# The weight folds dealt into the first loop of a six-layer attention stack, loads in the order of need, whole-array weights for the rows of maxima

**Profile.** How to read it: one execution, slowest core, us unless ns; L and a number is a source line. 1 busy time by engine, 2 the same in 40 slices (tenths; PEclk the granted TensorE clock), 3 DMA queues, 4 the chain that set the end, 5 groups by cost and what they waited for, 6 DMA issues and landing times.

```text
span 3738.4 us, 56881 instructions
## 1 busy us (share of the span) xinstructions
PE 3608.7 (97%) x20560; PEld 1824.9 (49%) x20852; DVE 2373.9 (64%) x6039; ACT 2099.5 (56%) x2671; POOL 1139.4 (30%) x1051
## 2 busy tenths in 40 slices
PE   5999999999999999999999999999999999999998
PEld 3645645544564554544455555454446455455343
DVE  2775585655686577665577557667557855766556
ACT  0565565555655556565655555656564655655555
POOL 2432232222442233222253223222235323312232
PEclk8999999999999999999999999999999999999999
DMA  5311221122231231121232122112233212112111
GB/s 206 115 59 52 83 94 42 61 63 94 79 108 43 69 108 60 44 77 54 93 101 82 51 76 90 52 43 77 63 99 106 94 52 83 63 41 74 46 63 49
DMA packets 259255, 280.85 MB, mean 75 GB/s; under 512 B 24978, under 2 KB 251154, under 8 KB 255378
## 3 DMA queue, kind: packets, MB, share of 16 engines
q1 hardware_dynamic: 257444, 276.41, 22.5%
q10 hardware_dynamic: 1536, 0.79, 0.1%
HBM read 196.63 MB, written 79.69 MB: 74 GB/s over the span
## 4 chain that ended last, share of the span: by engine, by line
PE 87%; DVE 7%; ACT 2%; issue 1%; DMA 1%; POOL 1%; SPq 0%; ACTq 0%; DVEq 0%; POOLq 0%; another core or an unknown queue 0%
PE pv L667 15%; PE st L642 14%; PE mx L613 13%; PE mx L730 9%; PE mx L590 9%; PE st L694 9%; PE st L599 4%; PE mx L704 4%; DVE row_max L876 3%; PE mx L676 2%; PE mx L727 2%; PE st L740 1%; ACT probs L790 1%; DVE mx L879 1%; PE st L621 1%
## 5 line engine op out<-in xcount | busy, mean ns | idle before, releaser
L790 ACT ACTIVATE probs<-st 128x1024 f32<-128x1024 f32 (+1 forms) x1344 | 1262.7, 976 | 573.2 <-PE st L642 416.8
L876 DVE TENSOR_REDUCE row_max<-mx 128x1 bf16<-128x512 f32 x2048 | 1293.4, 685 | 384.5 <-PE mx L613 207.0
L956 POOL TENSOR_TENSOR qm<-q_high,own_rows 128x512 bf16<-128x512 bf16 x768 | 791.0, 1039 | 1752.8 <-PE mx L613 897.6
L613 PE MATMUL mx<-k_high,qm 128*128 128x512 bf16 (+3 forms) x2780 | 812.1, 341 | 32.2 <-DVE row_max L876 6.8
L642 PE MATMUL st<-q_packed,k_packed 97*128 97x512 bf16 (+2 forms) x3072 | 812.4, 343 | 10.3 <-ACT probs L790 1.9
L667 PE MATMUL pv<-probs,va 128*32 128x512 f32 (+2 forms) x6144 | 705.9, 531 | 7.6 <-DVE row_max L879 3.5
L613 PEld LDWEIGHTS mx<-k_high,qm 128*128 128x128 bf16 x3072 | 272.5, 97 | 524.9 <-issue 140.0
L879 DVE CUSTOM_DVE_ANT_0 mx<-mx,tab 128x192 f32<-128x192 f32 (+4 forms) x1024 | 400.1, 444 | 135.4 <-PE mx L613 130.3
L642 PEld LDWEIGHTS st<-q_packed,k_packed 97*128 97x128 bf16 (+1 forms) x3072 | 284.3, 98 | 349.9 <-ACT probs L790 89.6
L694 PE MATMUL st<-xT,w1s 128*128 128x512 f32 x768 | 340.6, 593 | 1.4 <-ACT probs L790 1.0
L901 DVE TENSOR_TENSOR y<-mx,row 128x256 f32<-128x256 f32 x224 | 93.8, 422 | 359.6 <-PE mx L730 353.2
(11 more groups left out here) (90 smaller groups left out, 3558.4 us busy)
## 6 DMA issues: line engine op xcount, KB each, us to landing
k_packed<-k_parts_dram SPq DMA_DIRECT2D x576, 128.0 KB, 2.7
q_packed<-q_parts_dram SPq DMA_DIRECT2D x576, 128.0 KB, 2.7
q_parts_dram<-q_low SPq DMA_DIRECT2D x96, 256.0 KB, 2.1
k_parts_dram<-k_low SPq DMA_DIRECT2D x96, 256.0 KB, 2.3
w1s<-w_dram SPq DMA_DIRECT2D x12, 1024.0 KB, 5.0
w2s<-w_dram SPq DMA_DIRECT2D x12, 1024.0 KB, 7.1
q_parts_dram<-q_high SPq DMA_DIRECT2D x48, 256.0 KB, 2.1
k_parts_dram<-k_high SPq DMA_DIRECT2D x48, 256.0 KB, 2.3
```

Of the source, the lines that this page charges most:

```text
L613: mm = pe.matmul(bank[:, 0:k1 - k0], qm[:, h % RING, i * P:(i + 1) * P], high["k"][s][:, t, k0:k1], start=True, stop=True)
L790: act.activation(dst[:, :, 0:w], held["scores", b, a, n, e][:, :, 0:w], ACT.Exp, scale=ATT_SCALE[a]) \
L876: ins = dve.tensor_reduce(top, scores, AX_X, ALU.max, negate=True)
L956: pool.tensor_tensor(qm[:, h % RING], high["q"][s][:, h // HT], own_rows[:, h % HT:h % HT + 1].to_broadcast([P, TOK]), ALU.mult) \
```

**Old kernel.**

| what | value |
|---|---|
| median of 3 runs | 3742.45 us (3741.68 to 3742.6) |
| profiled execution: its own time, its span | 3740.43 us, 3738.4 us |
| PE busy (share of the span) | 3608.7 us (97%) |
| DVE, ACT, POOL busy | 2373.9, 2099.5, 1139.4 us (64, 56, 30%) |
| the chain that ended last | PE 87%, DVE 7%, ACT 2%, issue, DMA and POOL 1% each |
| L546, 48 bias-column matmuls of the folds | 5.7 us |
| L621, 768 matmuls for rows of maxima | 74.0 us, 219 ns each; idle of the engine before them 4.0 us |
| L621, idle of the weight loads before them, put down to "issue" | 37.3 us, 89 times |
| first 40 us: bytes moved by DMA, first probs | 13.96 MB, at 100.01 us |

**Computes.**

```python
# for every attention a (0..5), with q from x and k, v from x or from the context
q = (xq @ wq + bq); k = (xk @ wk + bk); v = (xk @ wv + bv)      # 16 heads of 16
s = einsum('bhqd,bhkd->bhqk', q, k) * scale (+ bias, + mask)
x = layernorm(x + softmax(s) @ v @ wo + bo)
# attentions 2 and 3 (the second matrix of each pair folds into the first)
q = x @ sa_q_W.T + sa_q_b; q = einsum('bsd,hed->bhse', q, Wq) + bq     # k, v alike
# after attentions 1, 3 and 4
x = layernorm(x + gelu_or_silu(x @ W1 + b1) @ W2 + b2)
```

**Change tried.** The folds and bias rows become a fifth stream (digit 4) of the first loop. They use the mx banks, and their inputs lie in the tiles of the first feed-forward weights and in hid. The single wait for ten loads is replaced by one semaphore for each use: columns, tables, rows, each attention's matrices. The first input and the first attention's matrices are asked for right behind the columns; matrices of attentions 2 to 5 (all but the folded ones) and the first feed-forward weights are asked for in the first loop. row_max lies in another column order with 128 columns behind it, so that the L621 matmuls take 128x128 weights, of whose output rows the first four are used. All strings of MERGE are new. A memset of one row of packed k moves behind those that release ScalarE.

```diff
+def max_column(h, i):
+
+    return ((NG - 1 - h // GRP) * TT + i) * GRP + h % GRP
...
+def fold_stages():
+
+    for n in range(len(FOLDS)):
+        for t in range(KT):
+            yield "fold", 0, n, t
+        for t in range(KT):
+            yield "fold_bias", 0, n, t
+    yield "first_weights", 0
+    yield "spread", 0, 0
+    for n in range(len(BIASES)):
+        yield "bias_row", 0, n
+        if n + 1 < len(BIASES):
+            yield "spread", 0, n + 1
...
-    return [steps, maxima, between, context]
+    return [steps, maxima, between, context] + ([list(fold_stages())] if not j else [])
...
 MERGE = {
-    "first": "022001111011110110111110110111111111101110010101111010100111010111000111010010222222222220220222"
-           "0222002022220220200222202220222200",
...
+    "first": "022001141101110111001111444141110101111000111101101141110410111010111011011001141012222222222202"
+           "422444242444224244424244444220204042200242222402200422240220044000400",
...
-        row_max = [sb(f"row_max{s}", [P, TT, H], BF16) for s in range(SLOTS)]
+        row_max = [sb(f"row_max{s}", [P, TT * H + P], BF16) for s in range(SLOTS)]
...
+        flat_hid, flat_w1, flat_w2 = (t[:].rearrange("p k n -> p (k n)") for t in (hid, w1s, w2s))
+        fold_row = KT * D
+        fold_w = FF // D
+        ones = flat_hid[:, len(FOLDS) * fold_row:len(FOLDS) * fold_row + P]
+        bias_at = [[flat_hid[:, len(FOLDS) * fold_row + (1 + n * KT + k) * P:len(FOLDS) * fold_row + (2 + n * KT + k) * P]
+                    for k in range(KT)] for n in range(2)]
...
+        def fold_a(n):
+
+            return (flat_w1 if n < fold_w else flat_w2)[:, n % fold_w * fold_row:(n % fold_w + 1) * fold_row] \
+                .rearrange("p (k n) -> p k n", k=KT)
+
+        def fold_b(n):
+
+            return flat_hid[:, n * fold_row:(n + 1) * fold_row].rearrange("p (k n) -> p k n", k=KT)
...
-            sp.dma_start(fa, folds_a).then_inc(loaded, 16)
-            sp.dma_start(fb, folds_b).then_inc(loaded, 16)
-            sp.dma_start(col[:], cols).then_inc(loaded, 16)
-            sp.dma_start(row[:], rows).then_inc(loaded, 16)
-            sp.dma_start(tab[:], tables).then_inc(loaded, 16)
-            sp.dma_start(eye[:], eye32).then_inc(loaded, 16)
-            sp.dma_start(own_rows[:], head_rows).then_inc(loaded, 16)
-            sp.dma_start(packed["q"][MAXROW + 1:MAXROW + 1 + SLOPES], q_slopes).then_inc(loaded, 16)
-            sp.dma_start(packed["k"][MAXROW + 1:MAXROW + 1 + SLOPES], k_slopes).then_inc(loaded, 16)
-            sp.dma_start(sq[:].rearrange("p s k n -> p (s k n)"), squares).then_inc(loaded, 16)
...
-            load_weights(0)
-            sp.wait_ge(ready, 1)
...
+            def load_squares(a):
+
+                first = SQ.index(f"o{a}") if a in FOLDED else SQ.index(f"q{a}")
+                last = SQ.index(f"o{a}") + 1
+                sp.dma_start(sq[:, first:last].rearrange("p s k n -> p (s k n)"),
+                             squares[:, first * KT * D:last * KT * D]).then_inc(sq_in[a], 16)
+
+            def load_inputs(s):
+
                 sp.dma_start(xT[s][:], cols_of(x_cols, s)).then_inc(xT_in[s], 16)
+
+            def load_context(s):
+
                 sp.dma_start(cT[s][:], cols_of(c_cols, s)).then_inc(cT_in[s], 16)
-            load_weights(0)
-            sp.wait_ge(ready, 1)
+
+            sp.dma_start(col[:], cols).then_inc(cols_in, 16)
+            sp.dma_start(own_rows[:], head_rows).then_inc(cols_in, 16)
+            load_inputs(0)
+            load_squares(0)
+            sp.dma_start(tab[:], tables).then_inc(tabs_in, 16)
+            sp.dma_start(eye[:], eye32).then_inc(tabs_in, 16)
+            sp.dma_start(packed["q"][MAXROW + 1:MAXROW + 1 + SLOPES], q_slopes).then_inc(tabs_in, 16)
+            sp.dma_start(packed["k"][MAXROW + 1:MAXROW + 1 + SLOPES], k_slopes).then_inc(tabs_in, 16)
+            load_inputs(1)
+            sp.dma_start(flat_w1, folds_a[:, 0:fold_w * fold_row]).then_inc(folds_in, 16)
+            sp.dma_start(flat_w2[:, 0:(len(FOLDS) - fold_w) * fold_row], folds_a[:, fold_w * fold_row:]).then_inc(folds_in, 16)
+            sp.dma_start(flat_hid[:, 0:len(FOLDS) * fold_row], folds_b).then_inc(folds_in, 16)
+            sp.dma_start(row[:], rows).then_inc(row_in, 16)
+            load_context(0)
+            load_squares(1)
+            load_context(1)
...
+                elif kind == "first_weights":
+                    for a in range(2, 6):
+                        load_squares(a)
+                    sp.wait_ge(*mx_filled.past(("fold", len(FOLDS) - 1, KT - 1)))
+                    load_weights(0)
...
-            for j, name in enumerate(FOLDS):
...
+                if kind == "fold":
+                    n, t = stage[2:]
+                    if n == 0 and t == 0:
+                        pe.wait_ge(folds_in, 3 * 16)
+                    bank = held["fold", n, t] = mx_bank()
+                    for k in range(KT):
+                        mm = pe.matmul(bank[:, 0:D], fold_a(n)[:, k, t * P:(t + 1) * P], fold_b(n)[:, k, :],
+                                       start=(k == 0), stop=(k == KT - 1))
+                    mm.then_inc(*mx_filled.mark(("fold", n, t)))
+                elif kind == "fold_bias":
+                    n, t = stage[2:]
+                    bank = held["fold_bias", n, t] = mx_bank()
+                    for k in range(KT):
+                        mm = pe.matmul(bank[:, 0:1], fold_b(n)[:, k, t * P:(t + 1) * P], cv(f"in_{FOLDS[n]}")[:, k:k + 1],
+                                       start=(k == 0), stop=(k == KT - 1))
+                    mm.then_inc(*mx_filled.mark(("fold_bias", n, t)))
+                elif kind == "bias_row":
+                    n = stage[2]
+                    pe.wait_ge(sq_in[int(BIASES[n][1][1])], 16)
+                    pe.wait_ge(*row_step.past(("spread", n)))
+                    bank = held["bias_row", n] = mx_bank()
+                    for k in range(KT):
+                        mm = pe.matmul(bank[:, 0:D], bias_at[n % 2][k], sqw(BIASES[n][1])[:, k, :],
+                                       start=(k == 0), stop=(k == KT - 1))
+                    mm.then_inc(*mx_filled.mark(("bias_row", n)))
+                elif kind == "project":
                     a, m = stage[2:]
+                    if b < SLOTS and a in FOLDED:
+                        pe.wait_ge(*mx_drained.past(("bias_row", len(BIASES) - 1)))
+                    elif b < SLOTS:
+                        pe.wait_ge(sq_in[a], 16)
...
-                        mm = pe.matmul(pair[0:GRP, 0, i * P:(i + 1) * P], row_max[s][:, i, g * GRP:(g + 1) * GRP],
-                                       tb("eye"), start=True, stop=True)
+                        c = max_column(g * GRP, i)
+                        mm = pe.matmul(pair[:, 0, i * P:(i + 1) * P], row_max[s][:, c:c + P], tb("eye"), start=True, stop=True)
...
-            dve.wait_ge(loaded, 16 * N_LOADS)
-            dve.wait_ge(pool_ready, 1)
...
-            dve.drain().then_inc(ready, 1)
+            dve.wait_ge(cols_in, 2 * 16)
...
+                if kind == "fold":
+                    n, t = stage[2:]
+                    dve.wait_ge(*mx_filled.past(("fold", n, t)))
+                    dve.tensor_copy(sqw(FOLDS[n])[:, t, :], held["fold", n, t][:, 0:D]) \
+                        .then_inc(*mx_drained.mark(("fold", n, t)))
...
             for s in range(SLOTS):
                 nc.gpsimd.memset(va[s][:], 0.0)
-            pool.drain()
-            nc.gpsimd.memset(packed["k"][MAXROW:MAXROW + 1], 1.0)
+                nc.gpsimd.memset(row_max[s][:], 0.0)
             pool.drain()
             for s in range(SLOTS):
                 ins = nc.gpsimd.memset(va[s][:, :, 0:H * VCOL].rearrange("p i (h c) -> p i h c", c=VCOL)[:, :, :, HD:VCOL], 1.0)
             ins.then_inc(pool_ready, 1)
             pool.wait_ge(pool_ready, 2)
-            pool.wait_ge(ready, 1)
+            nc.gpsimd.memset(packed["k"][MAXROW:MAXROW + 1], 1.0).then_inc(pool_ready, 1)
+            pool.drain()
+            pool.wait_ge(pool_ready, 3)
+            pool.wait_ge(cols_in, 2 * 16)
```

More of the change, by code:

```diff
@@ L76 @@
 FOLDS = [f"{m}{a}" for a in (2, 3) for m in ("q", "k", "v")]
+FOLDED = (2, 3)
+BIASES = [(f"bv{a}", f"o{a}", f"bo{a}") for a in (0, 1, 2, 3, 5)]
 COLS = ([(f"bv{a}", KT) for a in range(6)]
@@ L219, in streams @@
             context += context_stages(*LOOPS[j + 1])
-    return [steps, maxima, between, context]
+    return [steps, maxima, between, context] + ([list(fold_stages())] if not j else [])
 MERGE = {
-    "first": "022001111011110110111110110111111111101110010101111010100111010111000111010010222222222220220222"
-           "0222002022220220200222202220222200",
-    "01": "113220011011101113001111121110110121110110011011222122011111122113211002110110110112010222222220"
-           "02222220202202002220022200020222202022002200220",
@@ L228 @@
[L228 to L240, removed]
@@ L241 @@
```

(112 more changed lines are left out.)

**Effect.** Change in run time: -1.7%.

The kernel after takes 3677.2 us (3676.84 to 3677.68, 4 runs) against 3742.24 us: a ratio of 0.9826, 95% interval 0.981 to 0.9841, or 65 us less. The prediction was 3699 us with 3676 to 3717; the gain was half as large again as forecast.

What follows compares the result with a forecast made beforehand. The prediction took TensorE, busy for 97% of the span, to bound the kernel. From 3742 us it took 30 for the start, 12 for the rows of maxima and 0 for the order: 3700, stated as 3699 us, 8 in 10 between 3676 and 3717.

Steps and rivals of the forecast that it cites:

- The start: Before the first loop: 59 us less waiting, minus 26 us of folds moved into the loop and 3 us of queued loads, net 30 us.
- the first projection at about 10 us: Start of the kernel: needing only 1.6 MB of loads, the first projection starts at about 10 us, not 69.0, taking 59 us away.
- PE work of about 26 us: First loop: fold matmuls, bias columns and bias rows are not saved but move into a PE-bound loop, costing perhaps 26 us.
- the 2 us that folds and bias rows were to save: Folds and bias rows: 28 us of PE time becomes perhaps 26, as the bias rows no longer alternate with VectorE.
- The packed loads that queue behind others: First loop: the first packed loads queue behind about 8 MB of other loads, put at 3 us lost.
- The price of a change between wide and narrow weights: TensorE matmuls: each change between whole-array and narrow weights costs about 0.09 us, as the weight load isn't overlapped.
- The rows of maxima worth 12 us in any order: L621 matmuls: wide weights in 192 groups should give back 10 to 20 us, less a few for wider weights; taken as 12.
- 89 entries into narrow weights: L621 weight loads: an unoverlapped entry into narrow weights shows 89 times, with as many exits; basis of the 10 to 20 us.
- The new order worth nothing: New order of the loops: can do little for a TensorE that hardly waits; taken as 0, with 10 us either way.

**Why the prediction was right in direction and short in size.**

**The start (forecast 30 us, measured 33.3 us): right, and the largest part of the 65 us.** The prediction had the first projection at about 10 us instead of 69.0; it came at 7.95. It had the folds return as PE work of about 26 us; they took 24.4 us, and the first loop, from its first projection to its last `sums`, grew from 63.3 to 91.4 us. The reason given for the 2 us that folds and bias rows were to save was wrong in kind: the bias rows fell from 9.3 to 5.4 us because before 16 of their 20 matmuls ran at a granted clock of 0.50, and after at 1.00. The packed loads that queue behind others were put at 3 us; TensorE stood for 5.3 us ahead of the first scores, where before it did not wait. With the loads, the dealt folds and the first loop's string alone, the kernel took 3708.18 us against 3741.48. Most of that is the wait for ten loads that went: with the folds again run by themselves ahead of the loop, but their inputs loaded first, the kernel took 3686.83 us against 3677.2, so dealing them in is worth at most 9.6 us.

**The price of a change between wide and narrow weights (forecast 0.09 us): right.** A 512-column bf16 matmul is followed by the next wide one after 0.215 us, and by one with narrow weights after 0.309. The kernel after with its rows of maxima by 128x4 weights made 216 more changes, at 0.096 us 20.7 us; it took 3698.65 us, 21.5 more. The Trainium skill, TensorEngine Tiling (Array Packing), Key Properties, says that changing the tiling mode drains TensorE; by that rule the trace agrees, at some 0.1 us each time.

**The rows of maxima worth 12 us in any order: wrong.** The step that failed was to read the 89 weight loads that waited on "issue" as 89 entries into narrow weights. With wide rows the count is the same, 89 times and 36.9 us (37.3 us before). By the load just before each, 45 of the 89 before the change stood between the four loads of one group, 23 behind a values matmul, whose weights are narrow anyway, and only 21 behind a wide one. In the old order 181 of the 192 groups stood beside values matmuls, and wide rows moved the time from 3708.18 to 3709.6 us, that is not at all. Only in the new order, where 108 of 192 groups stand between wide matmuls, are they worth 21.5 us.

**The new order worth nothing, as TensorE "hardly waits": wrong, and the larger miss.** The new strings are worth 32.4 us with wide rows (3709.6 to 3677.2 us) and 9.5 us with narrow ones (3708.18 to 3698.65 us). The main cause of the gain over the forecast, shown by runs for some 14 of these 32 us, is that the new strings space the row maxima, so that TensorE waits less for VectorE to free one of three mx banks: matmuls held up behind a row maximum cost 55.0 us with the old strings and 24.1 us with the new, in three of four rounds of loops. Leaving out half of each unmasked maximum, and nothing of TensorE's work, sped the old order up by 22.0 us and the new by 7.7. That shows some 14 of the 32 us to be waits for those reductions. The other 18 us are put down to the same waits by the trace alone: shortening the masked maxima too sped both orders up by some 15 us and left 18.5 us between them, with 20.6 us more of such waits in the old. No run removes them, so what makes up these 18 us stays open.

The misreading was of the busy share. TensorE was shown 97% busy with 32.2 us of idle time before the maxima, but a matmul of 512 bf16 columns is shown with 0.38 us (0.34 is the mean with shorter ones mixed in) where it keeps the stream for 0.21, so a wait under 0.17 us is counted as busy and a longer one is cut by as much. The Trainium skill, Perfetto Trace Analysis, Tensor Engine Instruction, says that a matmul's end is estimated by the profiler and not observed; the trace agrees in that 0.38 us is shown where the next one starts after 0.215.

The parts of the change thus lean on each other: start 33 us, order alone 9.5, wide rows alone nothing, order and wide rows together 31 us. The prediction added them as if they didn't, and came to 43 us where 65 were measured.

**What to carry to other kernels.**

A TensorE shown busy to 97% can still wait: measure from the start of one matmul to the start of the next and compare with its columns, above all where several matmuls in a row go into a few banks that a slower engine drains. Here a group of narrow matmuls between wide ones cost about 0.1 us on each side, and nothing on the side where its neighbour was narrow; weigh a widened one together with the order that it makes possible. For a start-up, ask first which load the first matmul really needs.

**What the runs showed that was not expected.**

Weight width by itself cost nothing that these runs can tell: 768 loads of 128x128 instead of 128x4 left the time alone in the old order (the load took 98 instead of 84 ns, behind running matmuls). And spreading the maxima more evenly did not exhaust VectorE's part: with the unmasked maxima halved and the masked ones shortened, the new order still went from 3677.2 to 3654.41 us, although TensorE's work was unchanged.
